# Logits as extra columns of the value and output projections, and three PSUM tiles in other banks

## The edit

The router's and the tree's columns are appended to the value weights. Since the row is the sum of the attention's input row `h` and the projected sums, a logit is sd * (xn . w) + (sums . Wout . w), times the inverse deviation of the output row; w is made free of its mean first. The weights (Wout . w) are made on the chip at the start and in the routing stage, and stand as extra columns of the output weights. `hres` gets 21 more columns that carry the logits; GpSimd computes one more power (`sd`). The turn of the normalised outputs and the logits matmuls go, and in the second pipeline the normalised row itself goes. The output projection and, in the second pipeline, the turned inputs get places in `ps_t`; the relative scores go to columns 384 to 482 of the four score banks, with eight matmuls over 32 rows each instead of two over 128. The bias of the `kT` copies is added into the weights. The order of the calls on all three engines is new.

```diff
-AGES = [dict(..., on=8, ts=8, y=9, z=10, zt=11, lg=12),
-        dict(..., on=8, ts=8, y=9, z=10, zt=11, lg=12)]
+AGES = [dict(..., on=8, ts=8, y=9, z=10),
+        dict(..., on=8, ts=9, y=9, z=10)]
+LOGITS = [E, NODES]
...
+        ps_y_in = [ps_t[:, 256:256 + D + LOGITS[l]] for l in range(2)]
+        ps_x_in = [ps_s[:, 0, 0:256], ps_t[:, 0:256]]
+        ps_r_in = ps_s[:, :, 384:384 + A * REL]
...
                 def scores():
                     bank_s()
-                    after(pe, S["xT_sb"], done("xn"))
-                    after(pe, S["zT_sb"], done("zt"))
+                    after(pe, S["xT_sb" if l == 0 else "r_sb"], done("xn" if l == 0 else "r"))
...
                 def out_project():
-                    after(pe, S["v_sb"], done("v"))
-                    after(pe, S["o_sb"], before("o"))
                     after(pe, S["y_ok"], before("y"))
-                    pe_project(pe, ps_v[:, 0:D], oT0[b][:], oT1[b][:], o_w[l]).then_inc(S["y_ps"], 1)
+                    pe_project(pe, ps_y_in[l], oT0[b][:], oT1[b][:], o_w[l]).then_inc(S["y_ps"], 1)
...
                 def values():
-                    after(pe, S["y_ok"], before("y"))
-                    pe_project(pe, ps_v[:, 0:D], xT0[b][:], xT1[b][:], v_w[l]).then_inc(S["v_ps"], 1)
+                    pe_project(pe, ps_v[:, 0:D + LOGITS[l]], xT0[b][:], xT1[b][:], v_w[l]).then_inc(S["v_ps"], 1)
...
                 def sums(part):
-                        after(pe, S["y_ok"], done("y"))
...
                 def turn_sums():
-                    bank_t_free(before)
+                    after(pe, S["oT_sb"], before("ts"))
+                    after(pe, S["y_ok"], done("y") if l == 0 else before("y"))
+                    if l == 1:
+                        after(pe, S["xT_sb"], before("xn"))
...
-                def logits_of_outputs():
...
                 def relative():
-                    for s, cols in enumerate((slice(0, 2 * G * REL), slice(2 * G * REL, 3 * G * REL))):
-                        last = pe.matmul(ps_t[:, cols], qT[q4][:, s, :], relw[:, cols], start=True, stop=True)
+                    bank_s()
+                    for s, heads in enumerate((slice(0, 2), slice(2, 3))):
+                        for g in range(G):
+                            q = slice(32 * g, 32 * g + 32)
+                            dst = ps_r_in[:, g, :].rearrange("p (a j) -> p a j", a=A)[:, heads, :]
+                            last = pe.matmul(dst, qT[q4][q, s, :], rw[q, heads, g, :], start=True, stop=True)
...
                 def turn_inputs():
-                    bank_s()
-                    pe_transpose(pe, ps_s[:, 0, :], xn[st.two("xn")][:]).then_inc(S["xT_ps"], 1)
+                    if l == 0:
+                        bank_s()
+                    else:
+                        after(pe, S["oT_sb"], done("ts"))
+                        after(pe, S["y_ok"], done("y"))
+                    pe_transpose(pe, ps_x_in[l], xn[st.two("xn")][:]).then_inc(S["xT_ps"], 1)
-                def turn_outputs():
...
# PE order, first pipeline:  - values, queries_keys, out_project, turn_sums, turn_probs(0), sums(0),
#                              turn_inputs, turn_outputs, logits_of_outputs, sums(1), turn_probs(1), scores
#                            + values, queries_keys, out_project, turn_probs(0), sums(0), turn_inputs,
#                              sums(1), turn_sums, turn_probs(1), scores
# PE order, second pipeline: - logits_of_outputs, values, turn_sums, queries_keys, turn_inputs, turn_probs(0),
#                              out_project, relative, turn_outputs, sums(0), turn_probs(1), sums(1),
#                              turn_probs(2), scores
#                            + turn_sums, queries_keys, values, turn_probs(0), out_project, relative, sums(0),
#                              turn_probs(1), turn_probs(2), turn_inputs, sums(1), scores
...
                 def values():                                    # ScalarE
+                        act.wait_ge(S["sd_ok"], done("v"))
+                        act.activation(hres[:, bass.ds(st.tile("v"), 1), D:D + w],
+                                       ps_v[:, D:D + w].rearrange("p (o e) -> p o e", o=1), ACT.Identity, bias=0.0,
+                                       scale=sd[v][:, 0:1])
...
-                            bias = rel32s[to, half:half + 1] if l == 1 else 0.0
-                            ins = act.activation(kT[q4][to, a], of, ACT.Identity, bias=bias,
+                            ins = act.activation(kT[q4][to, a], of, ACT.Identity, bias=0.0,
...
                 def outputs():                                   # VectorE
-                        h = flat(row("y"))
-                        dve.tensor_tensor(h, ps_v[:, 0:D], h, ALU.add).then_inc(S["y_ok"], 1)
+                        w = D + LOGITS[l]
+                        h = flat(row("y", w))
+                        dve.tensor_tensor(h, ps_y_in[l], h, ALU.add).then_inc(S["y_ok"], 1)
...
# DVE order, second pipeline: - normalise_sums, add_relative, normalised_rows, expert_sum(0), maxima, outputs,
#                               subtract_maxima, expert_sum(1), normalised_outputs, expert_sum(2), ...
#                             + normalised_rows, normalise_sums(0), expert_sum(0), normalise_sums(1),
#                               expert_sum(1), add_relative, expert_sum(2), maxima, outputs, expert_sum(3),
#                               output_stats, expert_sum(4), subtract_maxima, output_moments
```

More of the change, by code:

```diff
@@ L193, in tower @@
         qk_w = [weights("wqk0", SLOTS * 128), weights("wqk1", SLOTS * 128)]
[L194 to L203, removed]
+        v_w = [weights(f"wv{l}", D + LOGITS[l]) for l in range(2)]
+        o_w = [weights(f"wo{l}", D + LOGITS[l]) for l in range(2)]
+        brs = sb("brs", [128, E])
+        hres = sb("hres", [128, NT, D + NODES])
+        rsza = sb("rsza", [128, NT])
         wk = [sb(f"wk{k}", [128, NT]) for k in range(TOPK)]
@@ L231, in tower @@
         mvz = two("mvz", [128, 2])
-        rsz = two("rsz", [128, 1])
+        sd = four("sd", [128, 1])
         vepsz = two("vepsz", [128, 1])
         zn = two("zn", [128, D])
-        zT0 = two("zT0", [128, 128])
-        zT1 = two("zT1", [D1 + 1, 128])
         mv = two("mv", [128, 2])
@@ L257, in tower @@
         oT1 = two("oT1", [128, 128])
+        wot_s = [prob[0], wo1t_s]
+        wot = [(w[:, 0:256], w[0:D1, 256:512]) for w in wot_s]
+        rel_row = wo1t_s[D1:D1 + 1, 256:256 + SLOTS * 128]
         at_lane = [kT[p][:, 0, :] for p in range(4)]
@@ L302, in tower @@
         M = [{n: [sem(f"L{l}_{n}{p}") for p in range(2)] for n in DMAS if n not in ONLY[1 - l]} for l in range(2)]
+        W_ = {n: [sem(f"W_{n}{l}") for l in range(2)] for n in ("sum", "centred", "ps", "ok")}
         dve_c = sem("dve_c")
@@ L338, in body @@
                 if st.has("z"):
-                    rsqrt(st.tile("z"), st.two("z"), "mvz_ok", mvz, "rsz_ok", rsz, vepsz)
+                    rsqrt(st.tile("z"), st.two("z"), "mvz_ok", mvz, "rsz_ok", rsza[:, bass.ds(st.tile("z"), 1)], vepsz)
                 if st.has("ln"):
-                    rsqrt(st.tile("ln"), st.two("ln"), "mvb_ok", mvb, "rsb_ok", rs2)
+                    rsqrt(st.tile("ln"), st.two("ln"), "mvb_ok", mvb, "rsb_ok", rs2[st.two("ln")][:],
+                          deviation=sd[st.four("ln")][:])
                 if st.has("emb"):
-                    rsqrt(st.tile("emb"), st.two("emb"), "mv_ok", mv, "rs_ok", rs)
+                    rsqrt(st.tile("emb"), st.two("emb"), "mv_ok", mv, "rs_ok", rs[st.two("emb")][:],
+                          deviation=sd[st.four("emb")][:] if l == 1 else None)
             pipeline(pool, ages, body, ch, 3 - l)
@@ L662, in turned_inputs @@
                         act.wait_ge(S["xT_ps"], done("xn"))
[L663 to L668, removed]
-                        act.wait_ge(S["zT_ps"], done("zt"))
-                        act.activation(zT0[b][:], ps_s[:, 1, 0:128], ACT.Copy)
-                        act.activation(zT1[b][0:D1, :], ps_s[0:D1, 1, 128:256], ACT.Copy).then_inc(S["zT_sb"], 1)
-                exponentials()
-                values()
-                if l == 1:
-                    logits_out()
-                    turned_sums()
-                queries()
-                if l == 1:
-                    turned_inputs()
-                keys_out()
-                if l == 0:
-                    turned_inputs()
-                turned_outputs()
-                if st.has("pt"):
-                    turned_probs(0)
-                if l == 0:
-                    logits_out()
+                        act.activation(xT0[b][:], ps_x_in[l][:, 0:128], ACT.Copy)
+                        act.activation(xT1[b][0:D1, :], ps_x_in[l][0:D1, 128:256], ACT.Copy).then_inc(S["xT_sb"], 1)
+                exponentials()
+                if l == 0:
+                    values()
+                    queries()
+                    keys_out()
+                    turned_inputs()
+                    if st.has("pt"):
```

(119 more changed lines are left out.)

152 lines of the change are left out of this document (63 added, 89 removed).

## What the kernel has to compute

```python
h = L0_tok(x, types)                                   # embedding + layernorm (gamma, beta)
h = h + L0_attn(_layernorm(h))                         # 12 heads of 16, softmax(q k / 4) v, Wout, bout
h = h + L0_ffn(_layernorm(h))
h = h + L1_attn(_layernorm(h))                         # scores + rel_scores, q . rel_emb[clip(s - t, -16, 16)]
h = h + L1_ffn(_layernorm(h))

# L0_ffn, per token row xf (layernormed):
logits = xf @ Wr + br                                  # 192 x 8
top_g, top_i = top_k(softmax(logits), 2)
out = sum over the 2 experts of g * (gelu(xf @ W1[e] + b1[e]) @ W2[e] + b2[e])

# L1_ffn, per token row:
all_logits = inputs @ weights_in.T                     # 192 x 21
# from node 0, ten steps to child 2n+1 or 2n+2 (capped at 20) by the sign of the logit
out = sum over visited nodes of gelu(logit) * weights_out[node]
```

## Where the time went without the edit

| | |
|---|---|
| time, median of 3 | 1817.16 us (1811.78 to 1818.65) |
| profiled execution | 1803.75 us, span 1802.0 us |
| busy, share of the span | PE 91%, PEld 83%, DVE 73%, ACT 65%, POOL 35% |
| first pipeline | about 45 to 450 us |
| experts | about 560 to 1120 us |
| second pipeline | about 1170 to 1690 us |
| tiles that pass | 37 from 200 to 450 us, 45 from 1200 to 1600 us |
| score additions with `relb`, 128x1536 (second) | 1758 ns each |
| copies of relative scores into `rpad` (second) | 1273 and 508 ns |
| copies of the turned outputs `zT` | 278 and 258 ns |
| `kT` copies, with bias (second), without (first) | 455 and 449 ns; 364 and 364 ns |

### Its profile

The page is one execution under the profiler, slowest core; times in us unless marked ns, Lnnn a source line. Parts: engine busy times, 40 slices in busy tenths (PEclk is TensorE's granted clock), DMA queues, the critical chain, the costliest instruction groups (busy, mean ns, idle before and its releaser), DMA issues. The chain is left out here.

```text
span 1802.0 us, 61049 instructions
## 1 busy us (share of the span) xinstructions
PE 1639.9 (91%) x19438; PEld 1502.1 (83%) x19438; DVE 1314.2 (73%) x2962; ACT 1172.8 (65%) x3337; POOL 629.7 (35%) x1326
## 2 busy tenths in 40 slices
PE   2999999999667999999999999589999999999965
PEld 2888888888556999999999999478888999888853
DVE  5888888888575555555555555388999999999855
ACT  2888888888455334334333333398999999999940
POOL 4455555454102222222222221334444444444200
PEclk9999999999778999999999999799999999999988
DMA  4122222222113888888888888377777777777614
GB/s 115 46 65 61 62 62 65 62 62 54 40 50 96 246 264 259 254 258 256 259 255 255 259 254 226 93 217 208 209 215 210 216 215 212 210 210 213 194 49 140
DMA packets 350241, 301.78 MB, mean 167 GB/s; under 512 B 44874, under 2 KB 315294, under 8 KB 350174
## 3 DMA queue, kind: packets, MB, share of 16 engines
q1 hardware_dynamic: 329838, 261.17, 50.1%
q0 software_dynamic: 16032, 37.51, 7.9%
q10 hardware_dynamic: 4304, 2.23, 0.5%
HBM read 207.77 MB, written 93.05 MB: 167 GB/s over the span
## 5 line engine op out<-in xcount | busy, mean ns | idle before, releaser
L1064 ACT ACTIVATE prob<-ps_s,b1s 128x256 f32<-128x256 f32 x426 | 179.0, 472 | 344.1 <-PE ps_s L1032 301.3
L1032 PE MATMUL ps_s<-xhi,w1hi_c 128*128 128x256 f32 x852 | 236.1, 295 | 1.6 <-ACT xhi L1057 1.6
L1032 PE MATMUL ps_s<-xhi,w1lo_c 128*128 128x256 f32 x852 | 226.2, 283 | 0.0
L1007 PE MATMUL ps_v<-probT,prob 128*128 128x192 f32 x852 | 208.3, 326 | 0.0
L1007 PE MATMUL ps_k<-probT,prob 128*128 128x192 f32 x852 | 208.1, 326 | 0.0
L396 PE MATMUL ps_q<-xT,wqk_c 128*128 128x128 f32 x1536 | 196.4, 279 | 0.5 <-ACT xT L664 0.5
L966 POOL DMA_INDIRECT xs<-zn_d,idx x71 | 68.9, 970 | 365.1 <-PE ps_t L996 363.4
L396 PEld LDWEIGHTS ps_q<-xT,wqk_c 128*128 128x128 f32 x1536 | 189.5, 195 | 1.0 <-ACT xT L664 1.0
L1032 PEld LDWEIGHTS ps_s<-xhi,w1hi_c 128*128 128x128 f32 x852 | 163.5, 192 | 2.0 <-ACT xhi L1057 2.0
L1032 PEld LDWEIGHTS ps_s<-xhi,w1lo_c 128*128 128x128 f32 x852 | 163.7, 192 | 0.0
L583 ACT ACTIVATE prob<-score 128x768 f32<-128x768 f32 (+1 forms) x128 | 149.1, 1165 | 3.0
(11 more groups left out here) (217 smaller groups left out, 4435.8 us busy)
## 6 DMA issues: line engine op xcount, KB each, us to landing
rel_d<-rpad SPq DMA_DIRECT2D x64, 864.0 KB
relb<-rel_d SPq DMA_DIRECT2D x64, 768.0 KB, 4.7
probT<-w2h SPq DMA_DIRECT2D x71, 576.0 KB
score<-w1h SPq DMA_DIRECT2D x71, 384.0 KB
score<-w1h SPq DMA_DIRECT2D x142, 192.0 KB
ys_d<-ys SPq DMA_DIRECT2D x71, 192.0 KB
tok<-b2h SPq DMA_DIRECT2D x71, 96.0 KB
posb<-pos_w SPq DMA_DIRECT2D x128, 48.0 KB
```

Source lines behind the costliest of these rows:

```text
L1007: last = pe.matmul(ps_y[s][:, 0:D], hT[b][:, c, s * 128:s * 128 + 128], w2[b][:, c, :], start=(c == 0), stop=(c == NI - 1))
L1032: last = pe.matmul(dst, w, x, start=(k == 0), stop=(k == len(terms) - 1))
L1064: last = act.activation(hT[b][:, c, :], ps_s[:, j, (c % 2) * BLK:(c % 2) * BLK + BLK], ACT.Gelu, bias=b1s[b][:, c:c + 1])
```

## Measured

Faster: a run takes 3.6% less time than it did.

The changed kernel takes 1746.11 us (median of 4, 1739.62 to 1748.81), the kernel before 1817.91 us on the same chip (median of 4). The ratio is 0.9636, 95% interval 0.9611 to 0.9661: 3.6% faster, 72 us by the medians. The two profiled executions, spans of 1802.0 and 1747.1 us, differ by only 54.9 us: the profiled one of before (1803.75 us) was faster than its timed ones, and the profiled one after (1748.81 us) was the slowest of four.

The account below looks back on a forecast made before the run. TensorE was taken to bound both pipelines before, VectorE after; 35 us off the first, 38 off the second, 8 off at the ends, 5 back: 76 us off, 1741 us, range 1712 to 1775.

Parts of the forecast that it names:

- TensorE alone sets both paces before: Both attention pipelines before: TensorE sets the pace, 6.76 us a tile in the first, 8.89 in the second, other engines close behind.
- the projection's own bank "helps": Both pipelines: the value bank no longer waits for the output addition, which helps; no size given.
- TensorE loses about 1.1 us a tile and its sum in the second pipeline falls to 7.5: Turn of normalised outputs (0.54 us) and logits matmuls (0.60) leave TensorE; second pipeline's TensorE falls to about 7.5 us a tile.
- The estimate for the eight small relative matmuls, 0.6 us: Second pipeline: relative scores go from two matmuls, 1.0 us a tile, to eight over 32 rows, 0.6 us.
- TensorE in the first pipeline falls below VectorE: First pipeline: TensorE loses about 1.1 us, VectorE keeps 5.85; with gaps 6.2 us a tile, 35 us off.
- VectorE sets the pace of the second at 8.3 us: Second pipeline: VectorE falls from 8.35 to about 8.0 us, with gaps 8.3 a tile; 38 us off over 64 tiles.
- The way to the other side: Second pipeline: addition, relative matmuls, copies and scores form one loop; at 10 us a tile, about 1855 us; slower: 0.04.
- the shorter pipelines give 8 us at the ends: Pipeline ends: two fewer steps at either end give perhaps 8 us; folding weights, late scaling and loads take 5 back.

## Afterwards

### Why the time was near the forecast, and which steps of it missed

The time came out at 1746.1 us where 1741 was forecast, inside 1712 to 1775. The main cause of the gain is the TensorE work that went away, 0.57 us a tile in the first pipeline and 0.67 in the second, which pays in full only because the output projection now stands in a bank that the values and the sums do not use. With like work put back on TensorE alone (0.80 and 0.82 us a tile, somewhat dearer than what was removed), banks and order as changed, the kernel took 1815.1 us against 1808.9 before: all of the gain was gone, of which up to 24 us, an estimate from these figures, are the dearer records. With the output projection alone put back into the value bank, and no work put back, it took 1825.0 us against 1810.7, all of the gain gone as well. With the work left out of the kernel before, in its old banks and order (router and tree then read other columns of the row), it took 1778.2 us against 1808.9, less than half of the gain, and none of it in the second pipeline.

Point by point:

- That TensorE alone sets both paces before: wrong for the second pipeline. With the turn of the outputs and the logits matmuls left out of the kernel before, the second pipeline took 548.7 us against 548.6. A busy share near 100% did not mean that less work would be less time: something beside TensorE held the same 8.71 us. The waits name a ring through the value bank: TensorE waits there 13.2 and 7.6 us in 400 for VectorE to read it. That fits the changed kernel with the projection put back into that bank, 8.67 us a tile with TensorE busy for 372.4 of 400 us, but in the old order the ring was not taken away by itself, and VectorE was 92% busy. The Trainium skill, "PSUM — Partial Sum Buffer", "PSUM bank collisions raise a hardware error", says to guard PSUM by bank and quadrant, not by address; this kernel guards it by the bank, so its tiles that share one wait for each other's readers. No run here takes those waits away inside one bank; what the trace shows is their length when the projection is back in the value bank, 0.46 us of TensorE and 0.29 us of VectorE a tile in the first pipeline, whose step is then 6.85 us and not 6.14.
- That the projection's own bank "helps": right, but I gave it no term in the sum. In the new order the whole gain hangs on it.
- That TensorE loses about 1.1 us a tile and its sum in the second pipeline falls to 7.5: mis-sized. When nothing else held the pipeline (half the transfers of the relative scores, input row later) TensorE was busy for 400 of 400 us and a tile took 7.90. I divided the busy time of each group by its tiles, and neighbouring records overlap. By start to start in the timeline of before, the four-record halves of the logits matmuls take 0.22 us each, not 0.30:

```profile
1448.50 0.30 PE L480 MATMUL ps_t<-win_c,zT 128*64 128x21 f32 x4
1448.73 0.30 PE L482 MATMUL ps_t<-win_c,zT 64*64 64x21 f32 x4
1448.95 0.59 PE L352 MATMUL ps_v<-wv_c,xT 128*128 128x192 f32 x2
```

  A turn of two records takes 0.22 us in the same view where I counted 0.54. The estimate for the eight small relative matmuls, 0.6 us, was right: they start at 1445.48 and the next group at 1446.06 in the changed kernel.
- That TensorE in the first pipeline falls below VectorE, which then sets the pace at 6.2 us: the number was near, 6.14, the reason at best half right. The 1.1 us were too much here too: the removed work took 0.57 us from start to start, and TensorE's busy time fell from 6.44 to 6.06 us a tile, not to 5.3. VectorE is busy for 196.0 of 200 us, but TensorE for 197.3, and with 0.80 us of work put back on TensorE the step grew by 0.75. Both engines are full. The gain there, 38.5 us, was forecast as 35.
- That VectorE sets the pace of the second at 8.3 us: the number was near, 8.35, the reason wrong. VectorE is busy for 359.3 of 400 us, 7.5 us a tile. It stands for GpSimd's inverse deviation, 0.69 us a tile; when the normalising was moved behind the sums that wait went, the wait for the relative scores grew from 7.1 to 29.1 us in 400, and the tile still took 8.35. With half of the relative scores' transfers as well it took 7.90. So more than one thing holds 8.35: the wait for GpSimd, and a loop that the change itself closes, in which the relative matmuls wait for the addition out of the score banks, and copies, store (5.7 to 6.2 us), load and the addition two tiles on wait for them. Half the transfers with the input row in its old place was not run. The gain there, 22.8 us, was forecast as 38, also because I took the tile before as 8.89 us from 45 tiles in 400 us; it was 8.71.
- The way to the other side that I named, a loop of the addition, the relative matmuls, the copies and the scores, did form, with the transfers in it. With GpSimd's wait gone it is what keeps the second pipeline at 8.35, but it did not stretch it to 10 us: all its parts but the transfers take under 2 us each.
- That the shorter pipelines give 8 us at the ends: half right. The stretch between the pipelines became 5.1 us shorter. The end of the kernel grew by 10.7: TensorE stood idle for 3.08 us at 1656 us and then worked at a granted clock of 0.50 to the end of the pipeline. With constant turns put into that wait the end took 8.7 us less, in one profile against one. Less work on TensorE is not the reason: with the work put back the clock fell as well and the end took 123.7 us.

The near total is therefore partly luck. In the profiled pair, which differ by 54.9 us, too much was expected of the second pipeline and of the end (38 us against 22.8, and a gain against a loss of 10.7); the medians differ by 72 us, and where the other 17 lie no profile shows.

What stays open: what the new banks and the new order are worth with exactly the old work, and how much of the 0.36 us a tile in the second pipeline comes from the relative matmuls in four row groups, from the dropped bias operand of the key copies (455 to 364 ns each), and from the order of VectorE. The latter were not taken apart.

### What to carry to other kernels

Before work is taken off the busiest engine, look whether a ring of waits has the same length: leave the work out in the old layout first, as here, where 0.57 us of TensorE's step left out made one pipeline 0.35 us a tile faster and 0.67 us made the other no faster. Give a tile that one engine writes and another must read at once a PSUM bank that the next matmuls do not need. When a buffer is moved into a bank that a later stage of the same tile releases, follow the loop once around, transfers included, and divide by the number of tiles in flight.

### What was not expected of the hardware

A 128x1 addition on GpSimd took 8 times as long beside one kind of VectorE operation. The timeline of the changed kernel, GpSimd:

```profile
1440.03 1.64 POOL L325 TENSOR_TENSOR veps<-mv,epsc 128x1 f32<-128x1 f32 x1 [0.84 <-DVE mv L838]
...
1446.40 0.20 POOL L325 TENSOR_TENSOR vepsz<-mvz,epsc 128x1 f32<-128x1 f32 x1
```

and VectorE at the same time:

```profile
1439.87 1.75 DVE L720 TENSOR_TENSOR score<-score,mx 128x1536 f32<-128x1536 f32 x1
...
1445.46 1.75 DVE L712 TENSOR_REDUCE mx<-score 128x12 f32<-128x1536 f32 x1
```

The addition of 1.64 us ends as the subtraction ends, and takes 0.20 us beside the maxima, which read one input; in the kernel before it took 191 ns. The Trainium skill, "SBUF — State Buffer", "Who interferes with whom", says that a VectorE instruction with two SBUF inputs contends with a GpSimd instruction that reads SBUF; the trace agrees, 1.64 us against 0.20.

TensorE's clock fell at the end of the second pipeline of the changed kernel: idle for 3.08 us, then a granted clock of 0.50 (1.2 GHz) for the almost 30 us that the pipeline still ran, with turns of 1.11 us in place of 0.60. The kernel before had 0.90 on average from 1710 to 1745 us: it too fell to 0.50, at about 1721 us behind an idle time of 1.79 us, but was back at 1.00 by 1728.
